# A six-sublayer decoder on eight cores: expert sum and ranks moved between VectorE and GpSimd, and constants loaded in another order

## The diff under test

The experts' ranks are computed on VectorE in three instructions instead of on GpSimd in five. For tiles 5 to 7, mix_experts multiplies and adds expert by expert out of PSUM, in two alternating running sums on VectorE, and the step f1_sum is gone; tiles 0 to 4 keep it. x is loaded in two halves after the identity alone; pack 2 moves into the first group of loads, and the context goes to its end; the spread matrix and packs 3 and 4 wait for the last evacuation of the relative products, packs 3 and 4 are cut into slices of 400 columns (7 and 5), and each load waits until the one before has landed. The table of costs, the arrival times, the offsets and with them the order of the steps on every engine are replaced.

```diff
+SUMMED_BY_POOL = 5
+def slices(pack, width):
+    columns = sum(w for _, _, w in PACKS[pack])
+    return [(pack, at, min(at + width, columns)) for at in range(0, columns, width)]
+LATE_LOADS = [("spread", 0, 20 * P)] + slices(3, 400) + slices(4, 400)
+LAST_LOAD = {pack: n for n, (pack, _, _) in enumerate(LATE_LOADS)}
-    ("f1_p", DVE, ["f1_exp"]), ("f1_rank", POOL, ["f1_p"]), ("f1_gates", DVE, ["f1_rank"]),
+    ("f1_p", DVE, ["f1_exp"]), ("f1_rank", DVE, ["f1_p"]), ("f1_gates", DVE, ["f1_rank"]),
-    ("f1_y", PE, ["f1_rank"], "S f1_y"), ("f1_mix", DVE, ["f1_y", "f1_gates"]),
+    ("f1_y", PE, ["f1_p"], "S f1_y"), ("f1_mix", DVE, ["f1_y", "f1_gates"]),
...
-                sp.dma_start(x_all[:, :, :], x_t.rearrange("t p d -> p t d")).then_inc(x_loaded, 16)
-                sp.dma_start(packs[0][:, :], A["pack0"][:, 0:packs[0].shape[1]]).then_inc(pack_loaded[0], 16)
+                sp.dma_start(packs[0][:, 0:P], A["pack0"][:, 0:P]).then_inc(ident_loaded, 16)
+                for h in range(HALVES):
+                    sp.dma_start(x_all[:, 4 * h:4 * h + 4, :], x_t[4 * h:4 * h + 4].rearrange("t p d -> p t d")).then_inc(x_loaded[h], 16)
+                sp.dma_start(packs[0][:, P:], A["pack0"][:, P:packs[0].shape[1]]).then_inc(pack_loaded[0], 16)
...
-                sp.dma_start(c_in, ctx_t.rearrange("t p d -> p t d")).then_inc(c_loaded, 16)
                 sp.dma_start(packs[1][:, :], A["pack1"]).then_inc(pack_loaded[1], 16)
                 sp.dma_start(mask_bs[:, :], A["mask_bs"]).then_inc(masks_loaded, 16)
                 sp.dma_start(mask_ss[:, :], A["mask_ss"]).then_inc(masks_loaded, 16)
-                sp.wait_ge(*done("p_skc", 0))
                 sp.dma_start(packs[2][:, :], A["pack2"]).then_inc(pack_loaded[2], 16)
-                sp.dma_start(spread_w[:, :], A["spread"]).then_inc(spread_loaded, 16)
-                for n, before in ((3, ("r_ca", 0)), (4, ("r_ca", 3))):
-                    sp.wait_ge(*done(*before))
-                    sp.dma_start(packs[n][:, :], A[f"pack{n}"]).then_inc(pack_loaded[n], 16)
+                sp.dma_start(c_in, ctx_t.rearrange("t p d -> p t d")).then_inc(c_loaded, 16)
+                def load_slice(n):
+                    if n:
+                        before = LATE_LOADS[n - 1][0]
+                        if before == "spread":
+                            sp.wait_ge(spread_loaded, 16)
+                        else:
+                            sp.wait_ge(pack_loaded[before], 16 * sum(load[0] == before for load in LATE_LOADS[:n]))
+                    else:
+                        sp.wait_ge(*done("r_ca", ROUNDS - 1))
+                    pack, at, end = LATE_LOADS[n]
...
+                    if t < SUMMED_BY_POOL:
+                        dve.tensor_tensor(gated[t], y, spread(gates[t], 2, D), ALU.mult).then_inc(did["f1_mix"], 1)
+                        return
+                    written = [0, 0]
+                    for e in range(E):
+                        i = e % 2
+                        total = gated[t][:, i, :]
+                        if e > 1:
+                            dve.wait_ge(dve_step, written[i])
+                        if e == 1:
+                            ins = dve.tensor_scalar(total, y[:, 1, :], gates[t][:, 1:2], None, ALU.mult)
+                        else:
+                            ins = dve.scalar_tensor_tensor(out=total, in0=y[:, e, :], scalar=gates[t][:, e:e + 1],
+                                                           in1=total if e else x[t], op0=ALU.mult, op1=ALU.add)
+                        steps[0] += 1
+                        written[i] = steps[0]
+                        ins.then_inc(dve_step, 1)
+                    dve.wait_ge(dve_step, steps[0])
+                    dve.tensor_tensor(hbuf[t], gated[t][:, 0, :], gated[t][:, 1, :], ALU.add).then_inc(did["f1_mix"], 1)
...
+                def ranks_of(t):          # on DVE; five instructions on POOL before
+                    dve.wait_ge(*done("f1_p", t))
+                    p = scratch[t][:, 16:24]
+                    lower, tied = pw[t][:, 1, 0:E * E], pw[t][:, 0, 0:E * E]
+                    link(dve.tensor_tensor(lower.rearrange("p (a b) -> p a b", a=E), spread(p, 1, E), spread(p, 2, E), ALU.subtract))
+                    link(dve.scalar_tensor_tensor(out=tied, in0=lower, scalar=0.0, in1=W["bc_lower"], op0=ALU.is_equal, op1=ALU.mult))
+                    dve.scalar_tensor_tensor(out=ranks[t], in0=lower, scalar=0.0, in1=tied, op0=ALU.is_gt, op1=ALU.add)
```

More of the change, by code:

```diff
@@ L203, in all_steps @@
     put("w_offc", 0, DVE, [("w_off", 0), ("w_cnc", 0)])
-    put("w_down", 0, PE, [], "M w_down")
+    put("w_down", 0, PE, [("w_load", LAST_LOAD[3])], "M w_down")
     put("w_downc", 0, ACTE, [("w_down", 0)])
@@ L208, in all_steps @@
     for n in range(2):
-        put("w_bx", n, POOL, [("w_half", 0)])
+        put("w_bx", n, POOL, [("w_half", 0)] + ([("w_load", LAST_LOAD[4])] if n else []))
         put("w_bv", n, PE, [("w_bx", n)], "M w_bv")
@@ L213, in all_steps @@
         put("w_boc", n, DVE, [("w_bo", n)])
+    for n, (pack, _, _) in enumerate(LATE_LOADS):
+        put("w_load", n, SP, [("w_load", n - 1)] if n else [("r_ca", ROUNDS - 1)])
     put("w_zero", 0, POOL, [("p_emb", 0), ("p_emb", 1), ("p_wide", 0)])
     put("w_half", 0, POOL, [])
-    put("w_bias", 0, ACTE, [("r", ROUNDS - 1), ("w_half", 0)])
+    put("w_bias", 0, ACTE, [("r", ROUNDS - 1), ("w_half", 0), ("w_load", LAST_LOAD[4])])
     put("w_table", 0, POOL, [("w_zero", 0)])
-    put("w_table", 1, POOL, [("r", ROUNDS - 1), ("w_offc", 0), ("w_upc", 0), ("p_skc", GROUPS - 1), ("p_sqc", GROUPS - 1)])
+    put("w_table", 1, POOL, [("r", ROUNDS - 1), ("w_offc", 0), ("p_skc", GROUPS - 1), ("p_sqc", GROUPS - 1)])
     for t in range(TILES):
@@ L233, in all_steps @@
         steps[("a2_xb", t)][2].append(("w_boc", 1))
+        if t == TILES // 2 - 1:
+            steps[("g0_samc0", t)][2].append(("w_up", 0))
         if t >= TILES // 2:
@@ L242, in all_steps @@
         steps[("f0_lg", t)][2].append(("w_cnc", 0))
+        steps[("f0_h", t)][2].append(("w_load", LAST_LOAD[3]))
+        steps[("a1_q", t)][2].append(("w_load", LAST_LOAD[3]))
+        steps[("a2_k", t)][2].append(("w_load", LAST_LOAD[4]))
+        steps[("g0_eq0", t)][2].append(("w_load", 0))
+    for t in range(SUMMED_BY_POOL, TILES):
+        engine, _, needs, takes = steps[("f1_mix", t)]
+        steps[("f1_mix", t)] = (engine, COST["f1_mix_all"], needs, takes)
+        del steps[("f1_sum", t)]
+        steps[("f1_add", t)][2].remove(("f1_sum", t))
+        steps[("f1_add", t)][2].append(("f1_mix", t))
     return steps
@@ L261 @@
 COST = {
-    "p_xT": (880, 1061), "p_qk": (881, 1024), "p_sq": (863, 1062), "p_bias": (261, 436), "p_sk": (1746, 1953),
-    "r": (1978, 2017), "rt": (928, 1061), "a0_s": (914, 1094), "w_lenT": (193, 283), "a0_v": (382, 452),
-    "w_qT": (238, 328), "a0_pT1": (493, 600), "a0_pT0": (437, 600), "w_cnT": (154, 224), "w_off": (480, 570),
[11 rows of a table removed]
-    "p_sqc": (607, 680), "w_len": (4606, 4691), "r_cb": (1202, 1287), "a0_vc": (480, 500), "w_cn": (2676, 2749),
[6 rows of a table removed]
-    "f1_add": (739, 823), "p_xTc": (476, 586), "p_own": (747, 687), "p_skc": (1030, 1140), "r_ca": (959, 1074),
[13 rows of a table removed]
@@ L297 @@
-    "w_zero": (5243, 5289), "w_css": (519, 561), "w_table": (1376, 1421), "a0_qm": (570, 612), "a0_sub": (2300, 2330),
[5 rows of a table removed]
[L303 to L306, removed]
-}
@@ L308 @@
-ARRIVES = {"w_down": 24000, "w_half": 12000, "p_xT": 6600, "p_sq": 7000, "p_sk": 9500, "p_sel": 8200, "p_wide": 6000, "p_emb": 8500, "w_len": 13000, "c_xT": 11500, "a0_xb": 13000, "a0_v": 13000, "w_qT": 17000}
+    "p_xT": (879, 1061), "p_qk": (859, 1023), "p_sq": (863, 1037), "p_bias": (239, 399), "p_sk": (1725, 1966),
+    "r": (1929, 2076), "rt": (873, 1037), "a0_s": (1024, 1094), "w_lenT": (214, 283), "a0_v": (361, 452),
+    "w_qT": (202, 273), "a0_pT1": (437, 600), "a0_pT0": (437, 600), "w_cnT": (133, 223), "w_off": (572, 642),
[11 rows of a table added]
@@ new lines @@
+    "p_sqc": (598, 682), "w_len": (5255, 5340), "r_cb": (1203, 1288), "a0_vc": (610, 554), "w_cn": (1240, 1325),
[6 rows of a table added]
+    "f1_add": (742, 828), "p_xTc": (476, 586), "p_own": (577, 687), "p_skc": (1033, 1143), "r_ca": (959, 1073),
[13 rows of a table added]
+    "w_zero": (5304, 5337), "w_css": (515, 557), "w_table": (1439, 1474), "a0_qm": (571, 612), "a0_sub": (2286, 2326),
[5 rows of a table added]
+    "a2_k": (232, 387), "w_down": (182, 272), "w_downc": (157, 263), "w_up": (1037, 1127), "w_upc": (482, 592),
+    "a0_lift": (1141, 1216), "a0_max": (1126, 1206), "a2_lift": (1130, 1213), "a2_max": (1126, 1207),
@@ new lines @@
+    "a2_sub": (2282, 2325), "f1_y": (1796, 1886), "f1_mix": (1130, 1217), "w_bx": (824, 859), "w_bv": (211, 281),
+    "w_bvc": (159, 266), "w_bo": (232, 387), "w_boc": (194, 281), "f1_sum": (3258, 3277), "f1_mix_all": (2387, 2475),
+    "w_load": (150, 2500),
+}
```

(81 more changed lines are left out.)

## The program it belongs to

```python
x = LN(x + attn_with_relative_positions(x))      # a0: 16 heads of 8, dist_emb on q and on k, softmax, Wo, inner LN
x = LN(x + deformable_attention(ctx, x))         # g0: 5 sampled keys a head at learned offsets, softmax over them
x = LN(x + top2_experts_gelu(x))                 # f0: 8 experts of 64 hidden units
x = LN(x + low_rank_attention(x))                # a1: 8 heads of 32, keys and values through 64 latent columns
x = LN(x + cross_attention(x, ctx))              # a2: 16 heads of 8, masked
# f1, the last sublayer
scores = max(x @ gate_W + gate_b, 1e-4); p = softmax(scores)
topk_idx = top_k(p, 2);  topk_mask = one_hot(topk_idx).sum(-2) > 0
w = max(p, 0.1);  w = w / w.take(topk_idx).sum();  comb = where(topk_mask, w, 0)
y = einsum('bsd,edf->bsef', x, expert_W) + expert_b
x = LN(x + einsum('bsef,bse->bsf', y, comb) / 2)
```

## The kernel as it stood

| | before |
|---|---|
| median of 3 runs (lowest to highest) | 347.36 us (346.72 to 351.27) |
| profiled execution: its own time | 347.69 us |
| profiled execution: span of the slowest core | 345.8 us (cores 339.9 to 345.8) |
| busy: PE, DVE, ACT, POOL | 293.9, 257.7, 240.4, 223.5 us |
| chain that ended last | PE 39%, DVE 26%, POOL 15%, issue 9%, DMA 4%, ACT 4% |

### Its profile

How to read it: one execution, slowest core, us unless ns; L and a number is a source line. 1 busy time by engine, 2 the same in 40 slices (tenths; PEclk the granted TensorE clock), 3 DMA queues, 4 the chain that set the end, 5 groups by cost and what they waited for, 6 DMA issues and landing times.

```text
span 345.8 us, 13517 instructions; the slowest of 8 cores (339.9 to 345.8 us)
## 1 busy us (share of the span) xinstructions
PE 293.9 (85%) x5247; PEld 233.2 (67%) x5247; DVE 257.7 (75%) x735; ACT 240.4 (70%) x628; POOL 223.5 (65%) x478
## 2 busy tenths in 40 slices
PE   1996899998888797969899998899898998889470
PEld 1595766976777785948887987788785865555320
DVE  1634539999963777896777899989999999876570
ACT  1253486888989778779989999897979646443111
POOL 1840026998556647850783575778875889897886
PEclk9999899999999968787999999999999999958785
DMA  7234300120010001010120010000000000000000
GB/s 150 70 119 165 119 4 2 33 62 2 14 39 4 4 4 47 4 48 2 47 48 6 3 37 15 3 4 3 2 2 1 10 3 3 14 2 0 1 17 23
DMA packets 11095, 9.80 MB, mean 28 GB/s; under 512 B 1145, under 2 KB 10441, under 8 KB 10906
## 3 DMA queue, kind: packets, MB, share of 16 engines
q1 hardware_dynamic: 11034, 8.94, 9.4%
HBM read 5.29 MB, written 0.52 MB: 17 GB/s over the span
## 4 chain that ended last, share of the span: by engine, by line
PE 39%; DVE 26%; POOL 15%; issue 9%; DMA 4%; ACT 4%; SPq 2%; POOLq 0%; DVEq 0%; ACTq 0%
PE banks L1024 6%; PE banks L765 5%; POOL rstd L1784 3%; PE banks L908 2%; DMA arena<-arena 2%; PE banks L746 2%; PE banks L881 2%; DVE rmax L1468 2%; SPq L677 2%; PE banks L1085 2%; DMA pack<-in_pack 2%; PE banks L1009 2%; DVE mix L1584 2%; PE banks L778 2%; PE banks L858 2%
## 5 line engine op out<-in xcount | busy, mean ns | idle before, releaser
L1282 ACT ACTIVATE arena<-banks 128x512 bf16<-128x512 f32 x80 | 44.1, 606 | 6.3 <-DMA arena<-arena 4.1
L1024 PE MATMUL banks<-arena 128*64 128x64 bf16 x1920 | 40.3, 201 | 5.8 <-issue 3.7
L1024 PEld LDWEIGHTS banks<-arena 128*64 128x64 bf16 x1920 | 36.7, 116 | 10.3 <-issue 7.9
L1795 POOL TENSOR_TENSOR slab<-slab,rmax 128x256 f32<-128x256 f32 x64 | 37.2, 615 | 2.2 <-DVE rmax L1468 2.2
L1229 ACT ACTIVATE x<-hbuf,mv,rstd 128x128 f32<-128x128 f32 x48 | 23.8, 499 | 19.8 <-POOL mv L1788 19.3
L1783 POOL TENSOR_SCALAR rstd<-mv 128x1 f32<-128x1 f32 x56 | 12.3, 220 | 36.8 <-DVE mv L1492 33.8
L1784 POOL TENSOR_TENSOR rstd<-rstd,mhalf 128x1 f32<-128x1 f32 x56 | 31.5, 563 | 4.7
L1807 POOL TENSOR_TENSOR arena<-slab,hbuf 128x320 f32<-128x320 f32 x32 | 26.6, 863 | 9.8 <-ACT slab L1291 9.6
L1291 ACT COPY slab<-banks 128x320 f32<-128x320 f32 x64 | 26.6, 438 | 6.9 <-PE banks L1024 6.1
L1819 POOL TENSOR_TENSOR arena<-slab,mix 128x320 f32<-128x320 f32 x32 | 23.6, 775 | 11.8 <-DVE mix L1599 11.7
L1225 ACT COPY slab<-banks 128x512 f32<-128x512 f32 x40 | 22.7, 590 | 6.2 <-PE banks L891 6.1
(11 more groups left out here) (244 smaller groups left out, 808.4 us busy)
## 6 DMA issues: line engine op xcount, KB each, us to landing
arena<-arena SPq DMA_DIRECT2D x16, 96.0 KB
arena<-arena SPq DMA_DIRECT2D x16, 94.5 KB
pack<-in_pack SPq DMA_DIRECT2D x1, 1378.0 KB, 7.1
pack<-in_pack SPq DMA_DIRECT2D x1, 969.0 KB, 5.0
pack<-in_pack SPq DMA_DIRECT2D x1, 568.5 KB, 5.5
x<-in_x SPq DMA_DIRECT2D x1, 512.0 KB, 6.1
slab<-in_ctx SPq DMA_DIRECT2D x1, 512.0 KB, 6.4
out<-x SPq DMA_DIRECT2D x8, 64.0 KB, 1.6
```

What stands on the lines that cost most here:

```text
L1024: mm = pe.matmul(ps[b * S:(b + 1) * S, k * 64:(k + 1) * 64], onehot[t][:, n % 4 * NK + k, b * S:(b + 1) * S], rhs, start=(part == 0), stop ...
L1282: act.activation(onehot[t][:, at:at + 4, :].rearrange("p n q -> p (n q)"), ps, ACT.Relu).then_inc(did[f"g0_hot{u}"], 1)
L1795: ins = pool.tensor_tensor(by_head[:, at], by_head[:, at], spread(rmax[t][:, at], 2, S), ALU.subtract)
```

## Timing with the edit

Run time went down by 1.5%.

| | before | after |
|---|---|---|
| median (lowest to highest) | 347.19 us (346.72 to 351.27, 4 runs) | 342.76 us (341.50 to 343.18, 4 runs) |
| ratio to before, 95% interval | | 0.9854 (0.9816 to 0.9893) |
| profiled execution: its own time | 347.69 us | 342.87 us |
| profiled execution: span of the slowest core | 345.8 us | 340.6 us |
| busy: PE, DVE, ACT, POOL | 293.9, 257.7, 240.4, 223.5 us | 293.5, 265.1, 239.4, 201.1 us |

The account below looks back on a forecast made before the run. The prediction took waits for pack 0 to bound the start, a TensorE hole the relative products and GpSimd the end. Gains of 1.5 + 2.5 + 4 = 8 us take 347.4 to about 339.5 us, range 333 to 346.

Parts of the forecast that it names:

- 1.5 us at the start: Start of the kernel: TensorE turns the first input about 2 us earlier, but the projection needs pack 0, so 1.5 us.
- 2.5 us of hole in the relative products: Relative products: most of TensorE's 2.69 us hole, taken for instructions fetched behind loads, goes with the loads moved: 2.5 us.
- 4 us at the end: End, where GpSimd sets the time: two sums off the chain (6.6 us) less 1.5 to 3 us of longer mixes.
- smaller holes while the slices load: Between 45 and 80 us: the moved loads run one at a time and could make smaller holes; no size given.
- the step that was named: Last chain: two GpSimd sums (6.6 us) leave it, less 1.5 to 3 us of longer VectorE mixes, leaving 4 us.
- the 2.7 forecast: End of the kernel: a sum on VectorE should cost about 2.7 us in place of the mix's 1.24.
- a rank takes 2.0 us off GpSimd and puts under 1 us on VectorE: Expert ranks near the end: each moved rank takes 2.0 us off GpSimd and costs VectorE under 1 us.
- The other side that was feared: Whole kernel: VectorE limits with the ranks, slices cause holes, new order loses the start's gain: 349 us; slower 0.05.

## Looking back

### Why the prediction came near, and where its steps failed

The forecast was 339.5 us in a range of 333 to 346, as a sum of 1.5 us at the start, 2.5 us of hole in the relative products and 4 us at the end. Measured were 342.76 us against 347.19: 4.4 us gained where 8 were forecast.

**The hole was sized well, and the 1.5 us at the start never came.** The start was to gain because TensorE could turn the first input about 2 us earlier. It did, 5.1 against 7.0 us (medians over the cores), but the first relative product came no earlier, at 22.2 us against 21.9. The relative products themselves took 2.7 us less, against 2.5 forecast. The lead of 5.0 us that the changed kernel has at the first softmax exponential looks like the forecast's start and hole, 4 us, but 2.6 us of it come from the new order behind the relative products, for which the forecast had put down nothing: that is luck.

**The step from there to the end failed.** The forecast carried its 4 us through and feared only smaller holes while the slices load, a term it put at nothing. By the ninth of ScalarE's 80 one-hots, at 94 us, the whole lead was gone (94.2 against 93.5 us). The main cause why the gain is half of the forecast is a wait that the new loads made: the last three slices of pack 4 stand behind the first table fill in SyncE's in-order queue, land by 80.4 us, and ScalarE (3.5 us) and GpSimd (2.3 us) stand for them with the steps of all tiles behind. Two runs show it. With the late loads early and whole again the holes return and the wait goes, and the time is the same, 342.46 us. With the slices issued ahead of that fill both are gone, and the time is 339.03 us, near the forecast; the ninth one-hot then comes at 89.5 us, 4.7 us sooner, and the kernel gains 3 to 5 us by the ways of comparing it. Part of the 4.7 us is TensorE's clock: behind the wait, from 82 to 92 us, it was granted 0.50 to 0.68 on seven of eight cores, and with the slices ahead 1.00 on six of them. That the wait brings the lower clock is likely and not shown, as one core waited as long and kept 1.00.

**The 4 us at the end came, but not by the step that was named.** From the last one-hot to the end the kernel takes 117.8 us in place of 121.6, 3.8 us less. The named step, two sums of 3.3 us off the chain against mixes longer by 1.5 to 3 us, did part of it: moving only the three sums, in the old order, gained 3.3 us by the medians (344.56 against 347.82 us) and 2.3 us by the ratio, and the stretch behind the last expert product became 2.4 us shorter; in the changed kernel the last sum on VectorE measured 2.5 us against the 2.7 forecast. In the changed kernel the stretch from the last exponential to the end is as long as before, 30.8 us both, since the 2.4 us were lost again between that exponential and the last expert product (21.2 us in place of 18.8), where a GpSimd sum of 3.3 us and the expert products of two tiles in a row, 6.6 us, stand in the chain. Its 3.8 us lie between the last one-hot and the last exponential (87.1 us in place of 90.8). The new order alone does not give all of them: with ranks and sums put back on GpSimd in that order the stretch takes 89.5 us.

**That a rank takes 2.0 us off GpSimd and puts under 1 us on VectorE was the wrong way to price it.** On its own, in the old order, the move of the ranks made the kernel 1.7% slower (353.32 us), with the last exponential 6.3 us later. VectorE was at 12.7 of 15 us busy there already (290 to 305 us, before), and its queue is in order: a rank put in ahead of a tile's maximum delays the subtraction on GpSimd and the exponential behind it; from 255 to 320 us GpSimd waited 12.3 us for the maxima. And beside a sum on GpSimd a rank took 2.0 us on VectorE, in two of the eight tiles. Which of the two weighs more was not separated. The Trainium skill, in "SBUF — State Buffer", section "Who interferes with whom", states that a VectorE instruction with two SBUF inputs contends with a GpSimd instruction that reads SBUF, and that the loser blocks for the whole instruction; the trace agrees, with 0.70, 0.77 and 0.49 us for rank instructions that take 0.23 us in other tiles, each ending within 0.1 us of GpSimd's.

**The other side that was feared** (VectorE takes the ranks where it is the limit, slices make new waits, 349 us) was right in its parts: the ranks alone cost 5.5 us, and the slices did make a new wait. In the new order the whole is still a gain. Ranks and sums moved in the old order gave 352.0 us, and loads and order with the ranks and sums left on GpSimd gave 353.87 us, both slower than before; of the moves tried by themselves in the old order only the three sums gained. What an order searched again for the old assignment, or for the sums moved and the ranks left, would give was not tried.

On the holes: in the changed kernel's relative products 0.30 us of the chain is a wait for nothing that the profile shows; with packs of 1378 and 969 KB loading at that time, in the changed kernel with its late loads put back early, it is 5.2 us (3.77 and 1.42). The Trainium skill, in "Runtime: NRT & Kernel Launch", section "Instruction fetch mechanics", states that each engine's instruction memory is refilled by DMA in blocks of 16 KiB while it runs; the trace agrees with 2 instruction packets, 0.03 MB, in 10 us of the relative products. The timing points to these refills: in the two kernels that load there, the longest hole ends 2.2 to 2.5 us after the start of an instruction packet on 15 of 16 cores, and that packet came 5.3 to 9.2 us behind the one ahead of it, where 4.0 us is the usual distance without the loads. How a load would hold a refill back is not shown.

### What to carry to other kernels

When loads are moved out of one stage's way, follow each of them to its first reader and through the queue that issues it: three slices behind a table fill in an in-order queue took back a lead of 5 us here, and issuing them ahead of the fill won 3 to 5. Look also at which steps wait: ScalarE stood for biases of a later sublayer that its queue held early; holding them later was not tried. And look where a gain at one point comes from before calling a term right: the earlier start was gone by 22 us. Work moved between engines is priced by what stands behind it in the receiving queue and by what the other engine does at that moment, not by its busy time alone. And in a kernel whose queues are ordered by a search, a part tried alone in the old order or taken out of the new one may be slower than either whole (352.0 and 353.9 us around 347.2 and 342.8).

### What the runs showed of the hardware

Rank instructions of 128x64 floats took up to 0.77 us on VectorE in place of 0.23 while GpSimd ran 128x256 additions in SBUF, each ending within 0.1 us of GpSimd's. TensorE's longest holes, 2.7 and 3.8 us in the chains shown, came and went with loads of 1.4 and 1.0 MB although it waits for none of them, and on 15 of 16 cores the longest ended 2.2 to 2.5 us after the start of a late instruction packet. And a wait of 3.5 us on ScalarE was followed by a granted clock of 0.50 to 0.68 on seven of eight cores for the next 10 us: on these the ninth one-hot came 11.2 to 12.6 us behind the first, and 9.3 us on the core that kept 1.00.
